# Attention scores copied to SBUF by ScalarE, maxima taken there by an accumulating VectorE operation

## The chip, the cores and the metric

The kernel runs on one core of one Trainium2 chip. Its time is device microseconds (us) of that core; a run is one execution, and the figure given for a kernel is the median of its runs. The chip's engines have names of their own in the rows: PE is TensorE (matmuls; PEld its weight loads), DVE is VectorE, ACT is ScalarE, POOL is GpSimd, SP is SyncE, which here only issues DMAs.

## The reference, cut to what matters

The computation is one layer of a small language model on 4 sequences of 1024 tokens with width 256: a token stage (embedding, 4-head attention, feed-forward), a 16-head attention with contextual position encoding (CoPE), and a routed feed-forward with 8 experts. The change lies in the second:

```python
sim = jnp.einsum('bid,bjd->bij', q, k) * scale
sim = sim + _cope(q, sim, pos_emb)
attn = jax.nn.softmax(sim, axis=-1)
out = jnp.einsum('bij,bjd->bid', attn, v)
```

For each of 4 x 16 heads `sim` has 1024 x 1024 scores. The softmax needs each row's maximum, the exponentials of score minus maximum, and their sum.

## The kernel before

The kernel is a row of stages, one after the other: `token_stage`, `cope_stage`, `verdict_stage`, `general_cope_stage` (skipped by a flag for these inputs), `route_stage`, `expert_stage` and `combine_stage`. The change lies wholly in `cope_stage`.

`cope_stage` goes through 32 pairs of heads (`NPAIR`); a pair has two heads e = 0, 1. For each pair there are 8 query tiles of 128 rows (`T`), so 256 tile numbers n, and for each n and e one tile of scores: 128 rows x 1024 keys, f32, in a PSUM tensor `score[e]` of two banks. There is one such tensor per head and no second set.

The work is ordered by slots `(i, t)`, i the pair and t = 0 to 7. All engines walk the same list of slots, each with its own part of it, in program order, and meet through semaphores:

- **TensorE**, `scores(n)` with n = 8i + t + 1, so one tile ahead of the slot: four matmuls q x k per tile pair (L656), then the position term is added into columns 0 to 159 by an identity matmul of `f` (L659). Then the jobs of `turns(i, t)`: four "T" jobs transpose the exponentials of the slot's own tile into the three shared PSUM tensors `bank` (L670); "PV" multiplies them with the values; "q", "k", "V" are projections for later pairs, "tail" and "tab" give the gates and the tables of the position term (both L730), "bc" spreads reciprocals, "out" is the output projection. `take` waits until the bank's last user has emptied it.
- **ScalarE**, in a slot: copies the four transposed tiles out (`turned_exps`, L799), then `exps(n)`: two exponentials straight from PSUM with minus the maximum as bias and the row sum as accumulator output (L807), then empties the banks of the slot's other jobs: L840 the gates ("tail", slot 5), L850 the tables ("tab", slot 7).
- **VectorE**, in a slot: one part of the position term of the next pairs (`hinge_slot`: mostly chained pairs of L954 and L959 on 128 x up to 2560 elements; in slot 7 the scans L922 and L929 ahead and the first table product L937 behind), with `maxima(n)` between the two parts of it: two `reduce_max` straight from PSUM (L970). Then the slot's small things (reciprocals, L981 normalising, L987 adding rows).

What frees `score[e]` for TensorE's next tile is the exponential of the tile before (`s_exp`), as it is the last reader. The transposes of tile n come behind the scores of n + 1 in TensorE's order. `f` of a pair is ready when VectorE has summed its last hinge in slot 6 of the pair before (`s_f`); TensorE's scores of the next pair wait for that.

Of the kernel before, what the change touches and what calls it, by code (L numbers as in the profile page):

```python
# [8 lines left out]
ALU = mybir.AluOpType  # L9
ACT = mybir.ActivationFunctionType  # L10
AX = mybir.AxisListType.X
ds = bass.ds

P = 128
B, S, D = 4, 1024, 256
R = B * S
T = S // P
# [5 lines left out]
NPAIR = B * H2 // 2  # L23
# [470 lines left out]
def cope_stage(nc, keep, a, saved, turned):  # L494
# [3 lines left out]
    with ExitStack() as ctx:  # L498
        def sb(name, shape, dt=F32):
            return ctx.enter_context(nc.sbuf_tensor(name, shape, dt))  # L500

        def sem(name):
            return ctx.enter_context(nc.semaphore(name))
# [14 lines left out]
        f = [sb(f"f{i}", [P, BLOCKS, 2 * T, PER]) for i in range(2)]  # L518
        tmp = sb("tmp", [P, BLOCKS * 2 * T * PER])
        tab = sb("tab", [P, KIND, 2 * T])  # L520
        seen = sb("seen", [P, 3, NPAIR])
        worst = sb("worst", [P, 4])
        ex = [sb(f"ex{e}", [P, S]) for e in range(2)]
        exT = sb("exT", [P, 2, 2, T, 2 * P])
        nmx, ssum = sb("nmx", [P, 2, T, 2]), sb("ssum", [P, 2, T, 2])
# [12 lines left out]
        s_fa, s_fd = sem("bank_full_for_act"), sem("bank_full_for_dve")  # L538
        s_ra, s_rd = sem("bank_read_by_act"), sem("bank_read_by_dve")
        s_kg, s_kt = sem("gate_keys_ready"), sem("tail_keys_ready")  # L540
        s_S, s_max, s_exp = sem("scores_ready"), sem("minus_max_ready"), sem("exp_ready")
        s_f, s_c, s_scan = sem("hinges_summed"), sem("dve_chain2"), sem("gates_summed")
        s_pv, s_rc, s_rcb, s_nrm = sem("quarter_multiplied"), sem("recips_ready"), sem("recips_spread"), sem("products_normalised")
        s_rev = sem("breach_known")
# [81 lines left out]
        def _(pe):  # L626
# [16 lines left out]
            def scores(n):  # L643

                pair, t = divmod(n, T)
                if t == 0:
                    pe.wait_ge(s_ra, number("k", pair, 1))
                    pe.wait_ge(s_kt, pair + 1)
                    pe.wait_ge(s_f, pair + 1)
                qp, kp, fp = q[pair % 3], k[pair % 3], f[pair % 2]  # L650
                for h in range(2):
                    for e in range(2):
                        at = slice(e * DH, (e + 1) * DH)
                        if n and h == 0:
                            pe.wait_ge(s_exp, 2 * (n - 1) + e + 1)
                        last = nc.tensor.matmul(score[e][:, h * HB:(h + 1) * HB], qp[at, t * P:(t + 1) * P],  # L656
                                                kp[at, h * HB:(h + 1) * HB], start=True, stop=(h == 1))
                for e in range(2):
                    nc.tensor.matmul(score[e][:, 0:TAIL], ident[:, :], fp[:, :, e * T + t, :],  # L659
                                     start=False, stop=True).then_inc(s_S, 1)  # L660
# [96 lines left out]
            for i, t in slots:  # L757
                n = i * T + t + 1
# [21 lines left out]
        @block.scalar  # L780
        def _(act):
            act.wait_ge(s_mix, 1)
            nc.scalar.activation(pmix[:, :], bank[NB - 1][:, 0:TAIL + KIND + 1], ACT.Copy).then_inc(s_pm, 1)
            act.wait_ge(s_pm, 1)
            act.wait_ge(s_set, 2)

            def full(j):
                act.wait_ge(s_fa, info[j][1])
                return bank_of(j)

            def turned_exps(j):

                _, pair, x, _ = j
                t, e, h = x // 4, x // 2 % 2, x % 2
                w = full(j)
                quarter = 4 * pair + t // 2
                if t % 2 == 0 and quarter >= 2:
                    act.wait_ge(s_pv, quarter - 1)
                nc.scalar.activation(exT[:, e, quarter % 2, 4 * h:4 * h + 4, t % 2 * P:(t % 2 + 1) * P],  # L799
                                     w[:, :].rearrange("p (k q) -> p k q", k=4), ACT.Copy).then_inc(s_ra, 1)  # L800

            def exps(n):

                pair, t = divmod(n, T)
                for e in range(2):
                    act.wait_ge(s_max, 2 * n + e + 1)
                    nc.scalar.activation(ex[e][:, :], score[e][:, :], ACT.Exp, bias=nmx[:, pair % 2, t, e:e + 1],  # L807
                                         accum_out=ssum[:, pair % 2, t, e:e + 1]).then_inc(s_exp, 1)

            def keys(j):  # L810

                _, pair, h, _ = j
                w, kp = full(j), k[pair % 3]
                bias = pmix[:, TAIL + KIND:TAIL + KIND + 1]
                if h == 0:
                    if pair:
                        act.wait_ge(s_kt, pair)
                        act.wait_ge(s_ra, number("tail", pair - 1, 5))
                    nc.scalar.activation(kg[:, :], w[:, 0:TAIL], ACT.Copy, scale=DH ** -0.5).then_inc(s_kg, 1)
                    nc.scalar.activation(kp[:, TAIL:HB], w[:, TAIL:HB], ACT.Identity, bias=bias, scale=DH ** -0.5).then_inc(s_ra, 1)  # L820
                else:
                    nc.scalar.activation(kp[:, HB:S], w[:, :], ACT.Identity, bias=bias, scale=DH ** -0.5).then_inc(s_ra, 1)

            def values(j):

                _, pair, h, _ = j
                w = full(j)
                if h == 0 and pair >= 2:
                    act.wait_ge(s_pv, QUARTERS * (pair - 1))
                nc.scalar.activation(v[pair % 2][:, 4 * h:4 * h + 4, :], w[:, :].rearrange("p (t d) -> p t d", t=4), ACT.Copy).then_inc(s_ra, 1)  # L830

            def tail(j):

                _, pair, x, _ = j
                m, e = divmod(x, 2)
                t0, t1 = 3 * m, min(3 * m + 3, T)
                w = full(j)
                if x == 0 and pair:
                    act.wait_ge(s_scan, pair)
                nc.scalar.activation(gate[:, e * T + t0:e * T + t1, :], w[:, 0:(t1 - t0) * TAIL].rearrange("p (t c) -> p t c", t=t1 - t0),  # L840
                                     ACT.Tanh, scale=0.5).then_inc(s_ra, 1)

            def table(j):

                _, pair, x, _ = j
                m, e = divmod(x, 2)
                w = full(j)
                if x == 0 and pair:
                    act.wait_ge(s_f, pair)
                nc.scalar.activation(tab[:, :, e * T + 4 * m:e * T + 4 * m + 4],  # L850
                                     w[:, 0:4 * KIND].rearrange("p (t c) -> p c t", t=4), ACT.Copy).then_inc(s_ra, 1)

            def recips(pair, h):
                act.wait_ge(s_rc, 2 * pair + h + 1)
                nc.scalar.activation(rcb[:, :, :].rearrange("p t (e d) -> p t e d", e=2),
                                     rc[:, :, :].rearrange("p t (e o) -> p t e o", o=1).to_broadcast([P, HALF_TILES, 2, DH]),
                                     ACT.Copy).then_inc(s_rcb, 1)

            def spread(j):

                _, pair, h, _ = j
                w = full(j)
                if 2 * pair + h:
                    act.wait_ge(s_nrm, 2 * pair + h)
                nc.scalar.activation(rcT[:, :], w[:, :], ACT.Copy).then_inc(s_ra, 1)

            for i, t in slots:
                jobs = [j for j in turns(i, t) if j[3] == "act"]
                for j in jobs:
                    if j[0] == "T":  # L870
                        turned_exps(j)
                n = i * T + t + 1
                if 0 <= n < NPAIR * T:
                    exps(n)
                if t == 0 and 0 <= i - 1 < NPAIR:
                    recips(i - 1, 1)
                if t == 4 and 0 <= i < NPAIR:
                    recips(i, 0)
                for j in jobs:
                    kind, pair, x, _ = j  # L880
                    if kind == "q":
                        nc.scalar.activation(q[pair % 3][:, x * HB:(x + 1) * HB], full(j)[:, :], ACT.Copy).then_inc(s_ra, 1)
                    elif kind == "k":
                        keys(j)
                    elif kind == "V":
                        values(j)
                    elif kind == "tail":
                        tail(j)
                    elif kind == "tab":
                        table(j)  # L890
                    elif kind == "bc":
                        spread(j)
# [12 lines left out]
        def _(dve):  # L905
# [59 lines left out]
            def maxima(n):  # L965

                pair, t = divmod(n, T)
                for e in range(2):
                    dve.wait_ge(s_S, 2 * n + e + 1)
                    nc.vector.reduce_max(nmx[:, pair % 2, t, e:e + 1], score[e][:, :], AX, negate=True).then_inc(s_max, 1)  # L970

            def recips(pair, h):
                dve.wait_ge(s_exp, 2 * (T * pair + HALF_TILES * (h + 1)))
# [679 lines left out]
```

## Time and profile before

| | us |
|---|---|
| median of 3 runs | 5363.17 |
| lowest, highest | 5362.46, 5367.25 |
| the profiled execution's own time | 5363.4 |
| its span, first to last instruction | 5361.8 |
| VectorE busy in the span | 3941.3 (74%) |
| TensorE busy (matmul) | 3810.0 (71%) |
| ScalarE busy | 1786.6 (33%) |
| GpSimd busy | 187.9 (4%) |
| mean granted TensorE clock | 0.842 |

Busy shares are means over the whole span, over stages that have different limits. The token stage takes the first part of it, the attention stage runs from there to about 4580 us, and the experts come behind. A matmul's recorded end is modelled. A duration of VectorE and ScalarE has an end part that lies over the start of the next instruction, so the distance of two starts, where nothing waits, is somewhat less than the duration.

### The profile page before, as it was taken

To read this page: it belongs to the slowest core of one execution; us is meant where nothing else is said; L and a number is where in the kernel's file an instruction comes from. 1 tells how busy PE (TensorE), PEld (TensorE's weight loads), DVE (VectorE), ACT (ScalarE), POOL (GpSimd) and SP (SyncE) were. 2 spreads that over 40 slices of the span, in tenths; PEclk is the share of its full clock that TensorE was granted. 3 is DMA by queue.
4 is the path that set the end of the run, shared out by engine and by line. 5 is a ranking of instruction groups with operands and counts; after the bars stand their busy time and mean duration, and the time that the engine had idled before them with its cause. 6 is when DMAs were issued, how large, how long until landed. Compare 5 with 4: busy or idle time off the path is not lost. (4 is left out here: it accounts for less than half of the span.)

```text
span 5361.8 us, 49729 instructions
## 1 busy us (share of the span) xinstructions
PE 3810.0 (71%) x19144; PEld 2383.4 (44%) x19144; DVE 3941.3 (74%) x3444; ACT 1786.6 (33%) x3268; POOL 187.9 (4%) x212
## 2 busy tenths in 40 slices
PE   7668653777777777777777777777777778429992
PEld 2323322445545444444444444444544445316662
DVE  3443438999999999999999999999999996400102
ACT  3323311333433334333333433333433334201110
POOL 2000000000000000000000000000000000040004
PEclk9889876888888888888888888888888888569996
DMA  1000010000000000000000000000000000031213
GB/s 50 8 8 0 8 50 7 5 7 6 5 12 5 5 6 8 5 5 13 5 6 7 6 5 5 12 5 6 8 4 5 5 3 3 4 106 63 71 62 102
DMA packets 86500, 93.54 MB, mean 17 GB/s; under 512 B 19936, under 2 KB 75040, under 8 KB 86304
## 3 DMA queue, kind: packets, MB, share of 16 engines
q1 hardware_dynamic: 76448, 61.45, 3.7%
q0 software_dynamic: 9856, 29.37, 1.7%
q8 instruction: 136, 2.23, 0.2%
q14 instruction: 60, 0.49, 0.0%
HBM read 61.43 MB, written 29.36 MB: 17 GB/s over the span
## 5 line engine op out<-in xcount | busy, mean ns | idle before, releaser
L959 DVE TENSOR_TENSOR f<-f,tmp 128x2480 f32<-128x2480 f32 (+21 forms) x736 | 1189.2, 1616 | 25.2
L954 DVE SCALAR_TENSOR_TENSOR tmp<-p,tab 128x2480 f32<-128x2480 f32 (+21 forms) x736 | 1177.0, 1599 | 12.6
L656 PE MATMUL score<-k,q 64*128 64x512 f32 x2048 | 804.6, 817 | 401.0 <-ACT ex L807 244.6
L799 ACT ACTIVATE exT<-bank 128x512 f32<-128x512 f32 x1024 | 541.6, 603 | 1223.3 <-PE bank L670 1223.2
L807 ACT ACTIVATE ex<-score,nmx 128x1024 f32<-128x1024 f32 x512 | 570.4, 1118 | 941.1 <-DVE nmx L970 941.1
L670 PE MATMUL bank<-ident,ex 128*128 128x128 f32 x4096 | 572.5, 293 | 159.1 <-DVE rows L987 159.1
L970 DVE TENSOR_REDUCE nmx<-score 128x1 f32<-128x1024 f32 x512 | 603.2, 1219 | 49.5 <-PE score L659 41.8
L656 PEld LDWEIGHTS score<-k,q 64*128 64x128 f32 x2048 | 302.0, 249 | 718.7 <-ACT ex L807 373.3
L670 PEld LDWEIGHTS bank<-ident,ex 128*128 128x128 f32 x4096 | 509.6, 152 | 191.7 <-issue 165.9
L684 PE MATMUL pv<-exT,values 128*64 128x256 f32 x4096 | 470.3, 382 | 1.2 <-ACT exT L799 0.7
L684 PEld LDWEIGHTS pv<-exT,values 128*64 128x64 f32 x4096 | 285.1, 137 | 150.5 <-ACT exT L799 23.2
L1542 DVE COPY y<-py 128x512 f32<-128x512 f32 x32 | 22.1, 692 | 436.9 <-PE py L1513 436.9
L730 PE MATMUL bank<-kgate,q 64*128 64x160 f32 x1024 | 140.9, 422 | 221.9 <-ACT gate L840 211.4
L346 PE MATMUL score<-qT,kT 128*128 128x512 f32 x512 | 240.7, 608 | 74.0 <-ACT probs L269 70.9
L190 DVE TENSOR_REDUCE nmx<-score 128x1 f32<-128x1024 f32 x128 | 156.6, 1224 | 183.7 <-PE score L346 183.7
L659 PEld LDWEIGHTS score<-f,ident 128*128 128x128 f32 x1024 | 163.4, 207 | 253.3 <-issue 253.3
L730 PE MATMUL bank<-pmix,q 64*128 64x96 f32 x1024 | 102.0, 357 | 236.0 <-ACT tab L850 225.0
L697 PE MATMUL bank<-hT,wqk 128*128 128x512 f32 x512 | 264.6, 665 | 2.3 <-DMA wqk<-in_L_attn_Wkv 2.3
L659 PE MATMUL score<-f,ident 128*128 128x160 f32 x1024 | 228.9, 349 | 0.0
L1504 PE MATMUL ph<-xT,w 128*128 128x512 f32 x512 | 223.8, 598 | 6.6 <-DVE xT L1537 6.6
L1513 PE MATMUL py<-w,hT 128*128 128x256 f32 x1024 | 223.2, 380 | 5.5 <-ACT hT L1527 5.5
L269 ACT ACTIVATE probs<-score,nmx 128x1024 f32<-128x1024 f32 x128 | 142.5, 1113 | 250.8 <-DVE nmx L190 133.9
(155 smaller groups left out, 3504.7 us busy)
## 6 DMA issues: line engine op xcount, KB each, us to landing
w<-in_L_ffn_w SPq DMA_DIRECT2D x16, 1024.0 KB, 11.0
x<-sorted_rows SPq DMA_DIRECT2D x8, 1024.0 KB, 6.2
sorted_results<-y POOLq DMA_DIRECT2D x8, 1024.0 KB, 11.1
turned_rows<-hT SPq DMA_DIRECT2D x4, 1024.0 KB, 4.3
saved_rows<-rows SPq DMA_DIRECT2D x1, 4096.0 KB, 14.0
hT<-turned_rows SPq DMA_DIRECT2D x4, 1024.0 KB, 5.7
wqk<-in_L_attn_Wq SPq DMA_DIRECT2D x32, 128.0 KB, 2.3
wqk<-in_L_attn_Wkv SPq DMA_DIRECT2D x32, 128.0 KB, 2.3
```

The lines of the kernel that those rows point to most:

```text
L346: last = nc.tensor.matmul(score[k % 2][:, n * HB:(n + 1) * HB], kT[:, h, t * P:(t + 1) * P], qT[:, h // 2, n * HB:(n + 1) * HB], start=Tru ...
L656: last = nc.tensor.matmul(score[e][:, h * HB:(h + 1) * HB], qp[at, t * P:(t + 1) * P], kp[at, h * HB:(h + 1) * HB], start=True, stop=(h == 1))
L659: nc.tensor.matmul(score[e][:, 0:TAIL], ident[:, :], fp[:, :, e * T + t, :], start=False, stop=True).then_inc(s_S, 1)
L670: last = nc.tensor.transpose(w[:, i * P:(i + 1) * P], ex[e][:, kt * P:(kt + 1) * P], ident[:, :])
L684: last = nc.tensor.matmul(pv[at, half], v[pair % 2][:, kt, at], exT[:, e, c % 2, kt, :], start=(kt == 0), stop=(kt == T - 1))
L697: last = nc.tensor.matmul(w[:, :], wqk[:, 0 if kind == "q" else 1, c, :], hT[b % 2][:, c, h * HB:(h + 1) * HB], start=(c == 0), stop=(c == ...
L730: last = nc.tensor.matmul(ws[e][:, i * width:(i + 1) * width], q[pair % 3][at, t * P:(t + 1) * P], right, start=True, stop=True)
L799: nc.scalar.activation(exT[:, e, quarter % 2, 4 * h:4 * h + 4, t % 2 * P:(t % 2 + 1) * P], w[:, :].rearrange("p (k q) -> p k q", k=4), ACT ...
L807: nc.scalar.activation(ex[e][:, :], score[e][:, :], ACT.Exp, bias=nmx[:, pair % 2, t, e:e + 1], accum_out=ssum[:, pair % 2, t, e:e + 1]).t ...
L954: chain.link(nc.vector.scalar_tensor_tensor(line.rearrange("p (c r) -> p c r", r=PER), p2[:, a0:a1, :, :].rearrange("p a t r -> p (a t) r" ...
L959: last = nc.vector.tensor_tensor(part, part, line, ALU.add)
L970: nc.vector.reduce_max(nmx[:, pair % 2, t, e:e + 1], score[e][:, :], AX, negate=True).then_inc(s_max, 1)
```

## The change

In `cope_stage` alone. ScalarE copies each tile of scores from PSUM to a new SBUF tensor `sx[e]` at the head of its slot, before the transposed tiles are emptied. VectorE no longer reduces the PSUM tensor: one `tensor_scalar` with an accumulator output multiplies the copy by -1 in place and accumulates the minimum, which is minus the maximum of the scores. The exponential reads the negated copy from SBUF with scale -1. TensorE's next scores wait for the copy (`s_cp`) and no longer for the exponential.

```diff
+        sx = [sb(f"sx{e}", [P, S]) for e in range(2)]
...
                         if n and h == 0:
-                            pe.wait_ge(s_exp, 2 * (n - 1) + e + 1)
+                            pe.wait_ge(s_cp, 2 * (n - 1) + e + 1)
...
+            def copies(n):
+
+                for e in range(2):
+                    act.wait_ge(s_S, 2 * n + e + 1)
+                    if n:
+                        act.wait_ge(s_exp, 2 * (n - 1) + e + 1)
+                    nc.scalar.activation(sx[e][:, :], score[e][:, :], ACT.Copy).then_inc(s_cp, 1)
+
             def exps(n):
...
                     act.wait_ge(s_max, 2 * n + e + 1)
-                    nc.scalar.activation(ex[e][:, :], score[e][:, :], ACT.Exp, bias=nmx[:, pair % 2, t, e:e + 1],
+                    nc.scalar.activation(ex[e][:, :], sx[e][:, :], ACT.Exp, bias=nmx[:, pair % 2, t, e:e + 1], scale=-1.0,
                                          accum_out=ssum[:, pair % 2, t, e:e + 1]).then_inc(s_exp, 1)
...
                 jobs = [j for j in turns(i, t) if j[3] == "act"]
+                n = i * T + t + 1
+                if 0 <= n < NPAIR * T:
+                    copies(n)
                 for j in jobs:
                     if j[0] == "T":
                         turned_exps(j)
-                n = i * T + t + 1
                 if 0 <= n < NPAIR * T:
                     exps(n)
...
                 for e in range(2):
-                    dve.wait_ge(s_S, 2 * n + e + 1)
-                    nc.vector.reduce_max(nmx[:, pair % 2, t, e:e + 1], score[e][:, :], AX, negate=True).then_inc(s_max, 1)
+                    dve.wait_ge(s_cp, 2 * n + e + 1)
+                    nc.vector.tensor_scalar(sx[e][:, :], sx[e][:, :], -1.0, None, ALU.mult, ALU.min,
+                                            accum_out=nmx[:, pair % 2, t, e:e + 1]).then_inc(s_max, 1)
```

## Rows read from the trace of the kernel before

**Rows 1.** page, part 1, and VectorE's strip of part 2.

```profile
PE 3810.0 (71%) x19144; PEld 2383.4 (44%) x19144; DVE 3941.3 (74%) x3444; ACT 1786.6 (33%) x3268; POOL 187.9 (4%) x212
...
DVE  3443438999999999999999999999999996400102
```

**Rows 2.** stretch, its length, busy PE, PEld, DVE, ACT, POOL, clock, DMA.

```profile
909.70:4581.00 3671.30, 2723.38 (x15428) 1769.61 (x15428) 3407.22 (x2446) 1428.99 (x2692) 23.05 (x30) 0.85 0.02 6
```

**Rows 3.** VectorE groups, 1200 to 4500 us, with idle before and its releaser.

```profile
L970 DVE TENSOR_REDUCE nmx<-score 128x1 f32<-128x1024 f32 x458 | 539.5, 1219 | 17.7 <-PE score L659 10.7
...
L937 DVE SCALAR_TENSOR_TENSOR f<-p,tab 128x2560 f32<-128x2560 f32 x28 | 79.1, 2826 | 131.4 <-ACT tab L850 131.4
```

**Rows 4.** VectorE in order of time: start us, us, line, idle before.

```profile
2498.91 2.35 DVE L970 TENSOR_REDUCE nmx<-score 128x1 f32<-128x1024 f32 x2
2501.19 1.31 DVE L954 SCALAR_TENSOR_TENSOR tmp<-p,tab 128x1120 f32<-128x1120 f32 x1
...
2511.59 2.36 DVE L970 TENSOR_REDUCE nmx<-score 128x1 f32<-128x1024 f32 x2 [0.30 <-PE score L659]
...
2531.17 2.36 DVE L970 TENSOR_REDUCE nmx<-score 128x1 f32<-128x1024 f32 x2
2538.22 2.83 DVE L937 SCALAR_TENSOR_TENSOR f<-p,tab 128x2560 f32<-128x2560 f32 x1 [4.69 <-ACT tab L850]
...
2602.88 2.36 DVE L970 TENSOR_REDUCE nmx<-score 128x1 f32<-128x1024 f32 x2
```

**Rows 5.** TensorE in order of time, the same stretch.

```profile
2503.60 1.97 PE L730 MATMUL bank<-kgate,q 64*128 64x160 f32 x12 [6.13 <-ACT gate L840]
...
2507.48 3.52 PE L656 MATMUL score<-k,q 64*128 64x512 f32 x8
...
2596.93 1.99 PE L656 MATMUL score<-k,q 64*128 64x512 f32 x8
2598.85 0.81 PE L659 MATMUL score<-f,ident 128*128 128x160 f32 x4
```

**Rows 6.** ScalarE in order of time, from the last exponential of slot 7.

```profile
2533.56 1.11 ACT L807 ACTIVATE ex<-score,nmx 128x1024 f32<-128x1024 f32 x1
...
2534.66 0.86 ACT L850 ACTIVATE tab<-bank 128x384 f32<-128x384 f32 x2
2537.31 0.87 ACT L850 ACTIVATE tab<-bank 128x384 f32<-128x384 f32 x2 [1.79 <-PE bank L730]
```

**Rows 7.** VectorE groups by form, whole kernel, mean ns after the busy time.

```profile
L922 DVE TENSOR_TENSOR_SCAN tmp<-carry,gate 128x1280 f32<-128x1280 bf16 x64 | 177.1, 2810 | 38.1 <-ACT gate L840 38.0
...
L954 DVE SCALAR_TENSOR_TENSOR tmp<-p,tab 128x1040 f32<-128x1040 f32 x32 | 39.7, 1241 | 1.1
...
L64 DVE TENSOR_SCALAR x<-x,mv,rstd 128x256 f32<-128x256 f32 x64 | 21.4, 409 | 0.3
...
L945 DVE TENSOR_REDUCE seen<-tmp 128x1 f32<-128x320 f32 x32 | 15.6, 486 | 0.0
L1570 DVE SCALAR_TENSOR_TENSOR rows<-got,weight,rows 128x256 f32<-128x256 f32 x32 | 15.5, 485 | 1.1
...
L1341 DVE COPY normed<-n 128x2048 f32 x4 | 4.9, 1226 | 0.5
...
L1350 DVE MATCH_VALUE_LOAD best_i<-best,logit 128x8 f32 x32 | 2.3, 73 | 0.0
```

**Rows 8.** ScalarE groups by form, whole kernel.

```profile
L807 ACT ACTIVATION_READ_ACCUMULATOR ex<-score,nmx 128x1 f32 x512 | 102.0, 199 | 0.0
...
L855 ACT ACTIVATE rcb<-rc 128x512 f32<-128x512 f32 x64 | 39.7, 620 | 0.0
...
L865 ACT ACTIVATE rcT<-bank 128x512 f32<-128x512 f32 x64 | 37.7, 589 | 3.8 <-PE bank L741 3.8
...
L276 ACT ACTIVATE xT<-zp 128x1024 f32<-128x1024 f32 x8 | 8.1, 1018 | 67.1 <-PE zp L354 67.1
```

**Rows 9.** line L970, 4480 to 4600 us: what its engine sat idle for, times.

```profile
  PE score L659: 34.2, 8
```

More of the change, by code:

```diff
@@ L540, in cope_stage @@
         s_kg, s_kt = sem("gate_keys_ready"), sem("tail_keys_ready")
-        s_S, s_max, s_exp = sem("scores_ready"), sem("minus_max_ready"), sem("exp_ready")
+        s_S, s_cp, s_max, s_exp = sem("scores_ready"), sem("scores_copied"), sem("minus_max_ready"), sem("exp_ready")
         s_f, s_c, s_scan = sem("hinges_summed"), sem("dve_chain2"), sem("gates_summed")
```

## The prediction, made before the changed kernel was run

> **What bounds the kernel now.** I read the page's busy shares first, and its strip of forty slices: VectorE is at 74% over the span, but at nines from slice 8 to slice 33 [rows 1]. The reader is to see a stage there that VectorE holds alone. The view of busy time by stretch says it in numbers: from the first maximum to the end of the stage, 3671 us, VectorE is busy 3407 us (93%), TensorE 2723 (74%), ScalarE 1429 (39%) [rows 2]. Next, what ends VectorE's idle time in the steady part: of 3300 us it waits 131.4 us in 28 waits for ScalarE's tables, and 17.7 us ahead of the maxima, nearly all else is nothing [rows 3]. So each us that VectorE is given or spared in its own instructions counts fully, and a wait of VectorE counts fully; ScalarE has room, but only where VectorE doesn't wait for it. A pair takes some 115 us (3671 over 32 pairs), and VectorE's order of time shows two waits in it: 0.30 us for the scores of slot 6 and 4.69 us for the tables (2511.59, 2538.22) [rows 4].
>
> **The vector operation.** Removed: 512 reductions of 128x1024 from PSUM at 1219 ns [rows 3]. Added: 512 passes over 1024 elements from SBUF to SBUF with a running minimum, and whatever it takes to hand the accumulator out. Neither stands in the trace, so I bound them.
> The pass: an SBUF operation with one result per element takes 1241 ns for 1040 elements (L954) [rows 7]. Two reductions, 320 elements in 486 ns (from SBUF) and 1024 in 1219, give 1.041 ns per element (L945, L970) [rows 3, 7], so that 1024 elements cost 1241 - 16 x 1.04 = 1224 ns, 5 ns more than what goes. There is a faster rate in the trace: a copy of 2048 elements SBUF to SBUF in 1226 ns is half of that per element (L1341) [rows 7], and plain `tensor_scalar` seems to have it too (256 elements and two per-partition scalars in 409 ns, where the two-input form with one such scalar takes 485) (L64, L1570) [rows 7]. But no row in which a value runs along the elements has it: the SBUF reduction goes at one element per 1.04 ns, and the scan takes 2810 ns for 1280, twice slower (L945, L922) [rows 7]. The new pass carries a running minimum, so I take the rate of the reduction, and keep the others as rivals.
> The Trainium skill says of this in "SBUF — State Buffer", section "Who interferes with whom", that `tensor_scalar` can enter the two-port modes, but not in the form that also writes out its accumulator. By that the pass is the slow one; no row here shows the form. Against it, "VectorE: DVE Perf Modes", section "The perf-mode tier table", puts `tensor_scalar` on f32 in SBUF at 2x and `tensor_reduce` at 1x, and reads like a reason for this change; taken so, the result would be the third case below.
> Handing the accumulator out: ScalarE shows it as an instruction of its own, 199 ns each (L807) [rows 8]; the small state instruction of VectorE that is nearest takes 73 ns (L1350) [rows 7]. I take 75 ns, by the row of the same engine; the ends are 0 (it lies under the next start) and 199.
> Per maximum +5 + 75 = 80 ns, x 512 = **+41 us** (ends +3 and +104).
>
> **The copy.** 512 copies of 1024 elements from PSUM on ScalarE, 1018 ns each (L276) [rows 8], are 521 us more for an engine with 2242 us free in the stage [rows 2]. They cost only where VectorE then waits, as its maximum now needs scores and copy. By slots:
> - *Slot 6.* VectorE already waits 0.30 us: the scores start at 2507.48, right behind the gate matmuls, which went in turn with ScalarE's emptying, and that came behind the exponentials of slot 5 [rows 4, 5]. The old wait for the exponential isn't what holds these scores, so nothing comes earlier. The copy lies between: +1.02, with the hand-over 1.05 us. Its second copy lies beside the first maximum. 31 pairs have a full slot 6: +33 us. Ends: the score matmuls take 3.52 us here and 1.99 at 2596.93 [rows 5]; were they fast here, the wait would shrink by 1.5 and its old part be gone too: -0.3 x 31 = -9 us. The other end is a second slot of this kind, +62.
> - *Slot 4*, the next tightest. Scores end at 2599.66 (2598.85 + 0.81) [rows 5], VectorE comes at 2602.88 [rows 4]. Two copies end by about 2601.7: hidden, with 1.2 us to spare, more for the first.
> - *Slot 7.* The copies stand before the transposed tiles, and the exponentials here wait for the maximum at 2531.17, which lies behind the scans, 19.6 us after that of slot 6 [rows 4]: two copies more have room there. Hidden. The tables' wait: maximum's end, second exponential at 2533.56, two tables, TensorE, two tables [rows 6], then L937 at 2538.22. That chain begins at VectorE's own maximum and neither copy nor the looser wait lies on it; it stays, as does its 4.69.
> - In the other slots the next maximum is further off than slot 4's, and TensorE's scores come no later than before; hidden. What the cover is worth: each slot where it fails costs up to 1.05 x 31 us.
>
> **The exponential from SBUF.** The nearest pair of rows: a copy of 512 elements takes 620 ns from SBUF and 589 from PSUM (L855, L865) [rows 8], so up to +31 ns; the first also spreads its input, so I take 20. Two exponentials lie on the chain of slot 6 and one on that of slot 7: 3 x 0.02 x 31 = +2 us (ends 0 and 3).
>
> **The looser wait.** TensorE's scores no longer wait for the exponential. In the steady part they come earlier than anybody needs them. Only in the last pair, where VectorE has no hinges left, does VectorE wait for scores: 34.2 us in 8 waits [rows 9]. There the scores may now run beside maximum and exponentials, but the copy comes in: I take 1 us per slot, **-8 us** (ends +5, -12).
>
> **Sum.** Against the profiled execution's own time 5363.4 (the runs' median is 5363.17, the same): +41 + 33 + 2 - 8 = +68, so **5431 us**.
>
> **The rivals.**
> 1. *Forecast:* rate of the reduction, small read-out, a wait at slot 6. 0.62.
> 2. *The same, dearer:* the read-out costs what ScalarE's does, and a second slot waits. +104 + 62 + 2 - 8 = +160: 5523. For it: ScalarE's row; against: VectorE's small instructions are short. 0.15.
> 3. *The other side, the double rate.* The pass takes 1226 - 1024 x 0.52 = 692 ns, with read-out 767, so 452 less per maximum: -231 us. Then ScalarE, with exponential and read-out at some 1.13 us apart (second exponential at 2533.56, tables at 2534.66 [rows 6] give 1.10), falls behind the maxima, and both waits, slots 6 and 7, grow by 0.4: (1.05 + 0.8) x 31 = +57. With +2 - 8: 5183. For it: the plain form's rate; against: no running value in the trace goes so. It decides as soon as the pass is under about 1.09 us, where the saving pays for the wait. 0.14.
> 4. *No difference:* read-out hidden, slot 6's scores at their fast rate. +3 - 9 + 2 - 8: 5351 to 5370. 0.05.
> 5. *The rate of the scan,* 2.2 ns per element: +1.1 us x 512, near 5950. One row speaks for it, the reduction against. 0.04.
>
> **How the numbers follow.** The time is the first case's. Its own range is 5390 to 5475. With the second case and the upper part of the fourth, 5370 to 5530 holds about 0.8; the third and fifth lie outside. Taking 0.2% (11 us) as what a measurement can tell from no change: faster 0.15, same 0.05, slower 0.80.
>
> **What would show it.** The group of L970's successor: one instruction near 1.22 us with a short one behind it (about 0.69 us is case 3, over 2 us case 5). In the view of waits, VectorE's idle time ahead of the maxima, released by ScalarE's copy, once per pair with about 1.35 us and nowhere else in the steady part; more places are case 2. The wait for the tables at 4.7 us. ScalarE busy 521 us more. The two starts of a pair of maxima 2.4 us apart to the next hinge, instead of 2.28 (2498.91, 2501.19) [rows 4]. Wrong would be above all a faster pass, or a pair that takes no longer than before.

## The result, and the profile after

The changed kernel takes 5386.18 us (median of 5 runs, 5384.59 to 5392.05) against 5363.17 for the kernel before, measured beside it (5 runs). The ratio is 1.0045 with a 95% interval of 1.0034 to 1.0056: 23 us slower. That is inside the range of the prediction (5370 to 5530), on the side that it gave 0.80, but under the 5390 at which the forecast case's own range begins, and a third of the 68 us that it forecast.

The page of the kernel after, its busy times and the three groups that the change touches (against the busy times in [rows 1]):

```profile
PE 3742.5 (70%) x19144; PEld 2342.8 (44%) x19144; DVE 3945.4 (73%) x3956; ACT 2258.0 (42%) x3780; POOL 186.7 (3%) x212
...
L816 ACT ACTIVATE ex<-sx,nmx 128x1024 f32<-128x1024 f32 x512 | 587.1, 1151 | 849.2 <-DVE sx L981 849.2
...
L809 ACT ACTIVATE sx<-score 128x1024 f32<-128x1024 f32 x512 | 495.6, 1022 | 644.2 <-PE score L660 644.2
...
L981 DVE TENSOR_SCALAR_CACHE_REDUCE sx<-sx 128x1024 f32<-128x1024 f32 x512 | 604.2, 1218 | 74.2 <-ACT sx L809 66.7
```

The exponential's group on the page of the kernel before:

```profile
L807 ACT ACTIVATE ex<-score,nmx 128x1024 f32<-128x1024 f32 x512 | 570.4, 1118 | 941.1 <-DVE nmx L970 941.1
```

ScalarE is busy 471 us more (2258.0 against 1786.6) and not the 521 foretold from 512 durations: the copies take 1022 ns each, but their group is busy 495.6 us in all, as the durations lie partly over one another. TensorE is busy 68 us less, VectorE 4 us more (3945.4 against 3941.3). That last number is the first surprise: the new operation is hardly dearer than the old. What VectorE does 1200 to 4500 us into the span, with the idle time ahead of each group, beside [rows 3]:

```profile
L981 DVE TENSOR_SCALAR_CACHE_REDUCE sx<-sx 128x1024 f32<-128x1024 f32 x452 | 533.4, 1218 | 42.5 <-ACT sx L809 35.7
...
L948 DVE SCALAR_TENSOR_TENSOR f<-p,tab 128x2560 f32<-128x2560 f32 x28 | 79.1, 2825 | 132.3 <-ACT tab L859 132.3
...
L981 DVE DVE_READ_ACCUMULATOR sx<-sx 128x1 f32 x452 | 37.6, 83 | 0.0
```

The pass takes 1218 ns in place of the reduction's 1219, and there is an instruction of its own behind it that reads the accumulator out, 83 ns. The idle time ahead of the maxima has grown from 17.7 us to 42.5 in this stretch, and its releaser is now the copy. The wait for the tables is what it was. The same slots as in [rows 4], in order of time, from slot 5 to slot 7:

```profile
2515.34 1.22 DVE L981 TENSOR_SCALAR_CACHE_REDUCE sx<-sx 128x1024 f32<-128x1024 f32 x1
2516.48 0.08 DVE L981 DVE_READ_ACCUMULATOR sx<-sx 128x1 f32 x1
2516.48 1.22 DVE L981 TENSOR_SCALAR_CACHE_REDUCE sx<-sx 128x1024 f32<-128x1024 f32 x1
2517.62 0.08 DVE L981 DVE_READ_ACCUMULATOR sx<-sx 128x1 f32 x1
2517.62 1.32 DVE L965 SCALAR_TENSOR_TENSOR tmp<-p,tab 128x1120 f32<-128x1120 f32 x1
...
2529.62 1.22 DVE L981 TENSOR_SCALAR_CACHE_REDUCE sx<-sx 128x1024 f32<-128x1024 f32 x1 [1.90 <-ACT sx L809]
...
2556.31 2.82 DVE L948 SCALAR_TENSOR_TENSOR f<-p,tab 128x2560 f32<-128x2560 f32 x1 [4.73 <-ACT tab L859]
```

ScalarE and TensorE between the exponentials of slot 5 and the copy of slot 6, in order of time:

```profile
2517.75 1.14 ACT L816 ACTIVATE ex<-sx,nmx 128x1024 f32<-128x1024 f32 x1
2519.36 1.02 ACT L849 ACTIVATE gate<-bank 128x480 f32<-128x480 f32 x2
...
2524.20 0.77 ACT L849 ACTIVATE gate<-bank 128x320 f32<-128x320 f32 x2 [1.12 <-PE bank L731]
2528.47 1.94 ACT L809 ACTIVATE sx<-score 128x1024 f32<-128x1024 f32 x2 [3.51 <-PE score L660]
```

```profile
2522.76 1.44 PE L731 MATMUL bank<-kgate,q 64*128 64x160 f32 x8 [0.72 <-ACT gate L849]
2523.95 3.65 PE L657 MATMUL score<-k,q 64*128 64x512 f32 x8
2527.54 1.33 PE L660 MATMUL score<-f,ident 128*128 128x160 f32 x4
```

The reader is to see two things. The read-out starts at 2516.48, and so does the next pass: its 0.08 us lie beside that pass, not ahead of it. From the first start to the next hinge a pair of maxima takes 2.28 us (2515.34 to 2517.62), as before. And ahead of slot 6's maximum VectorE now waits 1.90 us for the copy, where it waited 0.30 for the scores: ScalarE empties the gates behind the exponentials, TensorE's scores follow the gate matmuls, and the copy follows the scores. This pair shows the longest such wait. Before, the wait was about 0.3 us in 25 of the 31 pairs; now three lengths repeat from pair to pair, 1.90, about 1.24 and 0.69 us. The score matmuls ahead of them, 3.52 us before, take 3.65, 3.35 and 2.80 (at 2523.95, 2290.19 and 2407.36). TensorE's mean granted clock over them was 0.53 before, and 0.50, 0.55 and 0.67 in these three.

To say where the 21.2 us between the two profiled spans (5361.8 and 5383.0) lie, I cut each trace at four events: the first maximum of the attention stage, the last hinge (`f<-f,tmp 128x160`) of the last pair, the verdict stage's reduction, and the cast that ends the route stage's VectorE work. The view of busy time by stretch for two of these pieces, after and then before (columns as in [rows 2]):

```profile
910.58:4530.11 3619.53, 2597.26 (x14992) 1694.21 (x14992) 3383.73 (x2905) 1844.46 (x3112) 22.20 (x30) 0.85 0.02 6
4611.68:4706.96 95.28, 33.85 (x196) 31.12 (x196) 54.72 (x275) 21.85 (x32) 0.79 (x5) 0.58 0.01 1
```

```profile
909.74:4493.73 3583.99, 2647.29 (x14992) 1721.27 (x14992) 3379.57 (x2409) 1389.25 (x2618) 23.05 (x30) 0.85 0.02 6
4581.50:4685.31 103.81, 42.38 (x196) 39.68 (x196) 54.73 (x274) 21.82 (x32) 0.79 (x5) 0.52 0.01 1
```

| piece | before | after | difference |
|---|---|---|---|
| start to first maximum | 909.7 | 910.6 | +0.8 |
| steady part, 31 pairs with hinges | 3584.0 | 3619.5 | +35.5 |
| last pair | 87.8 | 81.6 | -6.2 |
| route stage | 103.8 | 95.3 | -8.5 |
| the rest | 676.5 | 676.0 | -0.5 |

In the steady part, VectorE's waits are, before and after (us in total, times, longest):

```profile
DVE f L937 <- ACT tab L850: 145.5, 31, 4.7
DVE nmx L970 <- PE score L659: 7.6, 25, 0.3
```

```profile
DVE f L948 <- ACT tab L859: 146.5, 31, 4.7
DVE sx L981 <- ACT sx L809: 38.2, 30, 1.9
```

38.2 - 7.6 = 30.6 us of added wait, 146.5 - 145.5 = 1.0 for the tables and 3383.73 - 3379.57 = 4.2 us of added VectorE work make 35.8, against 35.5 measured, so the sum closes. What it doesn't show is whether the copy's place is the cause of the wait, what the looser wait of TensorE is worth, and why a stage that the change doesn't touch is 8.5 us shorter.

### The profile page after: what moved, and what is told of

Read it like the earlier page. It is cut to its first block and busy times, and to the rows that moved or that the text cites. A ratio compares the mean times of both kernels' runs of the same rounds, so it can differ in the third digit from the quotient of the medians.

```text
span 5383.0 us, 51263 instructions
## 1 busy us (share of the span) xinstructions
PE 3742.5 (70%) x19144; PEld 2342.8 (44%) x19144; DVE 3945.4 (73%) x3956; ACT 2258.0 (42%) x3780; POOL 186.7 (3%) x212
## 5 line engine op out<-in xcount | busy, mean ns | idle before, releaser
L970 DVE TENSOR_TENSOR f<-f,tmp 128x2480 f32<-128x2480 f32 (+21 forms) x736 | 1189.2, 1616 | 25.3
L671 PE MATMUL bank<-ident,ex 128*128 128x128 f32 x4096 | 639.0, 306 | 594.8 <-ACT exT L800 250.8
L816 ACT ACTIVATE ex<-sx,nmx 128x1024 f32<-128x1024 f32 x512 | 587.1, 1151 | 849.2 <-DVE sx L981 849.2
L671 PEld LDWEIGHTS bank<-ident,ex 128*128 128x128 f32 x4096 | 530.6, 158 | 677.7 <-issue 522.9
L809 ACT ACTIVATE sx<-score 128x1024 f32<-128x1024 f32 x512 | 495.6, 1022 | 644.2 <-PE score L660 644.2
L657 PE MATMUL score<-k,q 64*128 64x512 f32 x2048 | 615.3, 725 | 154.3 <-DVE f L970 154.3
L981 DVE TENSOR_SCALAR_CACHE_REDUCE sx<-sx 128x1024 f32<-128x1024 f32 x512 | 604.2, 1218 | 74.2 <-ACT sx L809 66.7
L685 PE MATMUL pv<-exT,values 128*64 128x256 f32 x4096 | 511.1, 406 | 4.8 <-DVE prod L993 2.9
L657 PEld LDWEIGHTS score<-k,q 64*128 64x128 f32 x2048 | 220.8, 222 | 373.6 <-issue 366.2
L685 PEld LDWEIGHTS pv<-exT,values 128*64 128x64 f32 x4096 | 305.9, 146 | 177.9 <-issue 41.2
L190 DVE TENSOR_REDUCE nmx<-score 128x1 f32<-128x1024 f32 x128 | 156.6, 1224 | 183.7 <-PE score L346 183.7
```

What stands on the lines that cost most here:

```text
L671: last = nc.tensor.transpose(w[:, i * P:(i + 1) * P], ex[e][:, kt * P:(kt + 1) * P], ident[:, :])
L685: last = nc.tensor.matmul(pv[at, half], v[pair % 2][:, kt, at], exT[:, e, c % 2, kt, :], start=(kt == 0), stop=(kt == T - 1))
L809: nc.scalar.activation(sx[e][:, :], score[e][:, :], ACT.Copy).then_inc(s_cp, 1)
L816: nc.scalar.activation(ex[e][:, :], sx[e][:, :], ACT.Exp, bias=nmx[:, pair % 2, t, e:e + 1], scale=-1.0, accum_out=ssum[:, pair % 2, t, e: ...
L970: last = nc.vector.tensor_tensor(part, part, line, ALU.add)
L981: nc.vector.tensor_scalar(sx[e][:, :], sx[e][:, :], -1.0, None, ALU.mult, ALU.min, accum_out=nmx[:, pair % 2, t, e:e + 1]).then_inc(s_max, 1)
```

## The experiments

All were run beside the kernel before. The pieces are those of the table above, from each kernel's own profiled execution (one each, while the median is of all its runs); the wait is VectorE's idle time ahead of its maxima in the steady part.

| kernel | median us | steady | last pair | route | wait |
|---|---|---|---|---|---|
| before | 5363.2 | 3584.0 | 87.8 | 103.8 | 7.6 |
| the change | 5386.2 | 3619.5 | 81.6 | 95.3 | 38.2 |
| e1, reduction on the copy | 5380.5 | 3611.1 | 81.0 | 101.5 | 36.6 |
| e2, VectorE empties PSUM | 5342.3 | 3587.5 | 72.2 | 95.1 | 2.2 |
| e3, no copy in slot 6 | 5355.9 | 3584.5 | 80.1 | 101.3 | 0.9 |
| e4, no accumulation | 5144.2 | 3375.5 | 81.1 | 101.4 | 40.2 |
| e5, old wait of TensorE | 5403.2 | 3619.5 | 96.4 | 101.5 | 38.2 |
| e7, gates ahead | 5349.8 | 3582.2 | 81.8 | 106.2 | 0.0 |
| e8, before, shifted | 5367.2 | 3583.9 | 93.8 | 101.2 | 7.8 |
| e6, e2 with tables ahead | 5207.5 | 3447.6 | 71.2 | 103.7 | 13.3 |
| e9, e2 with both ahead | 5191.3 | 3434.9 | 72.2 | 106.2 | 0.0 |
| e10, before with tables ahead | 5216.3 | 3436.5 | 83.4 | 106.1 | 10.5 |
| e11, the change with both ahead | 5212.7 | 3440.6 | 81.2 | 101.3 | 0.0 |

**The old reduction, on the copy (e1).** The exponentials read the copy with scale 1, as it isn't negated.

```diff
-                    nc.vector.tensor_scalar(sx[e][:, :], sx[e][:, :], -1.0, None, ALU.mult, ALU.min,
-                                            accum_out=nmx[:, pair % 2, t, e:e + 1]).then_inc(s_max, 1)
+                    nc.vector.reduce_max(nmx[:, pair % 2, t, e:e + 1], sx[e][:, :], AX, negate=True).then_inc(s_max, 1)
```

> The changed kernel, but VectorE takes the maximum of the SBUF copy with the old reduce_max, so there is no accumulator read-out; exponentials read the copy with scale 1. Theory A (from the trace after): the read-out lies wholly under the next instruction (starts 1.14 us apart, as with the reduction), so nothing changes: 5384 us within 5, a pair of maxima 2.28 to 2.29 us from first start to the next hinge. Rival B (the prediction's term): the read-out costs 75 ns x 512 = 38 us and something else gave that back: 5348.

Measured: 5380.52 (5379.08 to 5387.14), ratio to before 1.0034 [1.0021, 1.0048]. The steady part is 8.4 us shorter than the change's, 1.6 of it less wait; the route stage is 6.2 longer, which hides most of that in the total. The pair of maxima and the hinge behind it, in order of time:

```profile
2488.12 2.34 DVE L981 TENSOR_REDUCE nmx<-sx 128x1 f32<-128x1024 f32 x2
2490.38 1.98 DVE L965 SCALAR_TENSOR_TENSOR tmp<-p,tab 128x1760 f32<-128x1760 f32 x1
```

2.26 us for a pair. So pass, write-back and read-out together cost (8.4 - 1.6) / 496 = 14 ns per maximum (the steady part has 496 of the 512) over a reduction of the same SBUF tile: theory A within its 5 us, and far from the 75 ns of rival B.

**VectorE empties PSUM itself (e2).** No copies on ScalarE:

```diff
-                            pe.wait_ge(s_cp, 2 * (n - 1) + e + 1)
+                            pe.wait_ge(s_max, 2 * (n - 1) + e + 1)
...
-                    dve.wait_ge(s_cp, 2 * n + e + 1)
-                    nc.vector.tensor_scalar(sx[e][:, :], sx[e][:, :], -1.0, None, ALU.mult, ALU.min,
+                    dve.wait_ge(s_S, 2 * n + e + 1)
+                    if n:
+                        dve.wait_ge(s_exp, 2 * (n - 1) + e + 1)
+                    nc.vector.tensor_scalar(sx[e][:, :], score[e][:, :], -1.0, None, ALU.mult, ALU.min,
```

> The accumulating operation of the changed kernel reads the scores from PSUM and writes the negated copy to SBUF itself; ScalarE makes no copies, exponentials read the copy, TensorE's next scores wait for the maximum. Theory A: all that made the change slower is the copy that lies between scores and maximum in slot 6 (31 us), so with 2.29 us for a pair of maxima the steady part is as before, +2 to +4 for the exponential from SBUF, and the last pair gains some 5: 5350 to 5365. Rival B: the accumulating operation is itself dearer than the reduction (read-out 75 ns, or slower from PSUM): 5400 or more.

Measured: 5342.32, ratio 0.9955 [0.9942, 0.9969], 21 us faster than before and 8 below what theory A had as its lowest. Its groups on VectorE, and the wait in the last pair:

```profile
L981 DVE TENSOR_SCALAR_CACHE_REDUCE sx<-score 128x1024 f32<-128x1024 f32 x512 | 606.5, 1222 | 33.7 <-PE score L660 24.2
```

```profile
  PE score L660: 22.0, 6
```

The same operation from PSUM takes 1222 ns, against 1218 from SBUF: reading PSUM costs it 4 ns. Both write to SBUF; a destination in PSUM was not tried. The steady part is 3.5 us longer than before, as expected; what I had too small was the last pair, 15.6 us shorter than before and not 5: TensorE may start the next scores as soon as the maximum has read the old ones, and no copy lies in between (22.0 us of waits there against 34.2 [rows 9]). The other miss is the route stage, again 8.7 shorter.

**No copy in slot 6 alone (e3).** VectorE reads PSUM for one tile number in eight:

```diff
+        def by_act(n):
+            return n % T != T - 1
...
-                if 0 <= n < NPAIR * T:
+                if 0 <= n < NPAIR * T and by_act(n):
                     copies(n)
...
+                    nc.vector.tensor_scalar(sx[e][:, :], (sx if by_act(n) else score)[e][:, :], -1.0, None, ALU.mult, ALU.min,
```

> The changed kernel, but in slot 6 of each pair (32 of 256 tile numbers) VectorE's accumulating operation reads the scores from PSUM and ScalarE makes no copy; all other tiles as in the change. Theory A: the added wait sits in slot 6 alone, so 31 us go: 5355 within 6, VectorE's idle ahead of its maxima in the steady part back to about 8 us from 38. Rival C: with 520 us more on ScalarE the copies are late in general and the wait moves to slot 4 or another: 5372 or more, with idle ahead of the maxima released by the copy still over 20 us.

Measured: 5355.93 (11 runs, 5343.66 to 5360.24), ratio 0.9982 [0.9973, 0.9991]. What ends VectorE's waits in its steady part:

```profile
DVE f L957 <- ACT tab L868: 146.5, 31, 4.7
DVE sx L994 <- PE score L669: 0.9, 6, 0.2
```

Seven eighths of the copies are still there, ScalarE still is busy 1790 us in the steady part, and the wait is gone (0.9 us). The wait belongs to one slot and not to ScalarE's load. Rival C falls. The runs of this kernel spread over 17 us, so the place rests on the steady part and its wait more than on the median.

**The gates ahead of the exponentials (e7).** All copies stay; ScalarE only does slot 5 in another order:

```diff
+                late = t not in (5,)
+                if late and 0 <= n < NPAIR * T:
+                    exps(n)
...
                     elif kind == "bc":
                         spread(j)
+                if not late and 0 <= n < NPAIR * T:
+                    exps(n)
```

> The changed kernel, copies in all slots, but in slot 5 ScalarE empties the banks of the gates before its two exponentials, not behind them. Theory A: slot 6's wait is a chain exponentials, gates, scores, copy; with the gates ahead the scores of slot 6 start some 4 us earlier and the copy is hidden: 31 us go, 5355 within 7, as in the run without a copy in slot 6. Rival B: the exponentials are then late, and a wait comes up elsewhere: 5372 or more.

Measured: 5349.76 (10 runs), ratio 0.9979 [0.9970, 0.9989]. ScalarE in slot 5, in order of time:

```profile
2501.36 0.65 ACT L874 ACTIVATE rcT<-bank 128x512 f32<-128x512 f32 x1
2502.75 1.03 ACT L849 ACTIVATE gate<-bank 128x480 f32<-128x480 f32 x2 [0.74 <-PE bank L731]
...
2506.08 0.77 ACT L849 ACTIVATE gate<-bank 128x320 f32<-128x320 f32 x2 [0.50 <-PE bank L731]
2506.74 1.15 ACT L816 ACTIVATE ex<-sx,nmx 128x1024 f32<-128x1024 f32 x1
...
2509.00 1.93 ACT L809 ACTIVATE sx<-score 128x1024 f32<-128x1024 f32 x2
```

The gates are emptied by 2506.8, the exponentials come behind, and the copies of slot 6 at 2509.00, right behind them. TensorE's last position term for these scores started at 2507.73 and took 0.83 us, so the copies wait for ScalarE's own work and no longer for the scores. VectorE waits for no maximum in the steady part. So the wait is a chain: exponentials of slot 5, gates in turn with TensorE, scores, copy; it goes if either end of it is taken off (e3, e7). The ten runs lie in two groups, 5347.7 to 5351.0 and 5359.2 to 5360.0; the profiled one is of the upper. More on that below.

**TensorE's old wait kept (e5).**

```diff
-                            pe.wait_ge(s_cp, 2 * (n - 1) + e + 1)
+                            pe.wait_ge(s_exp, 2 * (n - 1) + e + 1)
```

> The changed kernel with one part undone: TensorE's next scores wait for the exponential again (as before the change), not for the copy. Theory A: in the steady part nothing needs the scores earlier, so the 32 pairs take what they take in the change; in the last pair, where the loop over scores, copy, maximum and exponential is closed, each of 8 slots loses what the looser wait gave, about 1.5 to 2 us: 5396 to 5408. Rival B: the looser wait is also needed in the steady part, since the copy has made the way from exponential to maximum longer; then slots 0 to 2 show idle ahead of the maxima and it is above 5420. Rival C: it is worth nothing: 5386.

Measured: 5403.16, ratio 1.0076 [1.0062, 1.0090]: 17 us slower than the change. The steady part is the same to 0.1 us; the last pair takes 96.4 in place of 81.6. VectorE's idle time ahead of the maxima of the last pair, with the old wait and in the change:

```profile
  ACT sx L809: 43.1, 8
```

```profile
  ACT sx L809: 28.5, 7
```

The looser wait is worth 14.8 us, all in the last pair, where no hinge covers the loop. Theory A holds, rivals B and C fall.

**The accumulation left out (e4).** The maximum is not taken and the bias of the exponentials is zero, set once ahead of the stage, so the result is not a guarded softmax:

```diff
-                    nc.vector.tensor_scalar(sx[e][:, :], sx[e][:, :], -1.0, None, ALU.mult, ALU.min,
-                                            accum_out=nmx[:, pair % 2, t, e:e + 1]).then_inc(s_max, 1)
+                    nc.vector.tensor_scalar(sx[e][:, :], sx[e][:, :], -1.0, None, ALU.mult).then_inc(s_max, 1)
```

> The changed kernel with the accumulation left out: VectorE multiplies the copy by -1 with plain tensor_scalar and takes no maximum; the bias of the exponentials is zero (the result is not a guarded softmax). It prices the double rate of the third rival of the prediction. Theory A: the plain pass takes about 690 ns, so starts are 0.60 us apart in place of 1.14, 512 x 0.54 = 276 us go, of which waits for ScalarE in slots 6 and 7 give back 2 x 0.5 x 31 = 31: 5140 within 25. Rival D: VectorE is not alone the bound of the stage, and more than half comes back as waits: above 5250. Rival E: the plain form has no double rate on 1024 elements: 5384.

Measured: 5144.23, ratio 0.9588 [0.9574, 0.9603]. The pass and the waits of the steady part:

```profile
L982 DVE TENSOR_SCALAR sx<-sx 128x1024 f32<-128x1024 f32 x512 | 334.8, 690 | 84.9 <-ACT sx L809 73.1
```

```profile
DVE f L949 <- ACT tab L859: 162.9, 31, 5.3
DVE sx L982 <- ACT sx L809: 40.2, 30, 3.0
```

The plain form takes 690 ns for the same 1024 elements, the accumulating one 1218: the double rate is there, and the accumulator output is what gives it up. The steady part is 244 us shorter; VectorE's work fell by 266.6 (3383.7 to 3117.1) and 18.4 came back as waits (31 were expected); 4 of the difference stay unexplained. That also prices the bound: some nine tenths of what VectorE is spared reach the time.

**The kernel before, shifted (e8).** One memset of 128x6144 in the verdict stage:

```diff
+            nc.vector.memset(pad[:, :], 0.0)
             dve.wait_ge(s_line, 1)
```

> The kernel before, with one VectorE memset of 128x6144 f32 (some 6.4 us) put into the verdict stage, ahead of the route stage; all else is as before. Theory A: the route stage, whose small matmuls ran at the lower clock before the change and partly at the higher one after it, depends in its time on the moment at which it starts, not on the change: its length moves away from 103.8 us by 2 us or more, and the total is not 5369.6 (5363.2 + 6.4) but 5360 to 5368. Rival B: its length is a property of what the stages ahead did: it stays at 103.8 and the total is 5369.6 within 1.5.

Measured: 5367.20 (10 runs, 5364.29 to 5370.15), ratio 1.0007 [0.9998, 1.0017]. The memset took 5.18 us and not 6.4, and the piece that holds it grew by 6.0, so rival B would give 5369.1 over the 5363.1 measured beside it, and the median is 1.9 below that. The route stage takes 101.2 us in place of 103.8, little more than theory A's threshold of 2. In the profiled execution the first maximum, too, came 2.5 us earlier (907.2), in a part that this edit doesn't touch. So the numbers lie inside theory A, but they don't show it: one execution can differ from another by that much without any edit, as e7 and e9 show below.

The length of 103.8 is one of several. TensorE's 32 small matmuls, the third of four such bursts of the route stage, before (with the transposes ahead of them), in the change, and in e7:

```profile
4638.37 3.67 PE L1408 MATMUL work<-ident,n 128*128 128x128 f32 x16 [12.32 <-DVE n L64]
4642.72 6.99 PE L1415 MATMUL plog<-rw,nT 128*128 128x8 f32 x32 [0.69 <-ACT nT L1393]
```

```profile
4669.31 4.39 PE L1427 MATMUL plog<-rw,nT 128*128 128x8 f32 x32 [0.69 <-ACT nT L1405]
```

```profile
4640.01 6.99 PE L1430 MATMUL plog<-rw,nT 128*128 128x8 f32 x32 [0.69 <-ACT nT L1408]
```

The same 32 matmuls take 6.99 us or 4.39. TensorE idles 12.32 us ahead of such a burst's transposes in the kernel before. In the stretches above the mean granted clock of this stage is 0.52 before (nearly all of it at the lower of its two levels, 1.2 GHz) and 0.58 in the change. Over the thirteen profiled kernels, which have the same instructions in it, the stage takes 95 us (twice), 101 (six times), 104 (twice) or 106 (three times), at a mean granted clock of 0.58 to 0.59, 0.53 to 0.54, 0.52 and 0.50 to 0.51: the longer, the lower the clock. The length doesn't go with what was changed: with the same copies and waits, e1 and the change differ by 6. e7's two groups of runs, 11 us apart, are one program, and 11 us is the distance from 95 to 106; but only one execution of it was profiled, so that its other group is this stage too is argued and not shown. e9's four runs lie the same way, three at 5191 to 5192 and the profiled one, with 106.2 in this stage, at 5202.8. What decides the length in a given execution stays open.

**A version that beats both.** The largest wait of the kernel before, of the change and of e2 is the same: 4.7 us in 31 pairs, since ScalarE empties the tables behind the exponentials of slot 7. Emptied ahead of them, as the gates in e7 (`late = t not in (7,)`), on top of e2:

> The kernel in which VectorE empties PSUM itself (no copies on ScalarE), and in slot 7 ScalarE empties the four table banks before its two exponentials, not behind them. Theory A: VectorE's largest wait, 4.7 us in each of 31 pairs for the tables, is only the place of the tables behind the exponentials; it goes: 5342 - 140 = 5202 within 12. Rival B: the bound then passes to another wait (exponentials late for the transposes, TensorE), and half or more comes back: above 5265.

Measured: 5207.50, ratio 0.9711 [0.9696, 0.9726]. VectorE's wait for the tables is gone; what is left in the steady part:

```profile
DVE sx L984 <- PE score L660: 13.3, 21, 0.8
```

With both slots in the new order (`(5, 7)`), on e2; the 16 us in its expectation count 3.0 us of the last pair's wait with the 13.3 above:

> VectorE empties PSUM itself (no copies on ScalarE), and ScalarE empties both the gates of slot 5 and the tables of slot 7 ahead of the slot's exponentials. Theory A: the steady part has lost the 4.7 us wait already; what is left ahead of the maxima, 16 us, sits behind slot 5's chain and goes too: 5207 - 16 = 5191 within 8. Rival B: the exponentials of slots 5 and 7 are late by now and TensorE's transposes with them: 5207 or more.

Measured: 5191.33 (4 runs, 5190.95 to 5202.78), ratio 0.9676 [0.9660, 0.9692]; this is the fastest kernel that computes the whole softmax. On the kernel before, tables only:

> The kernel before, with the tables of slot 7 emptied ahead of the exponentials and nothing else changed. Theory A: the wait for the tables is independent of who reads the scores: 5363 - 145 + some 10 to 20 for the scores of slot 6 and of the first slots, which here also wait for the exponential: 5218 to 5240. Rival B: the single set of score tensors, freed only by the exponential, becomes the bound once the 4.7 us are gone: 5270 or more.

Measured: 5216.33, ratio 0.9721 [0.9705, 0.9737], 2 us under the lower end of theory A and far from rival B. The steady part takes 3436.5, 147.5 less than before: as much as the wait for the tables, 145.5. On the change, both:

> The changed kernel with all its copies on ScalarE, and with gates and tables emptied ahead of the exponentials. Theory A: the copies are a cost only where a slot leaves VectorE to wait for them; with slot 5's chain gone none does even at the shorter period: 5350 - 140 = 5210 within 12. Rival B: with the shorter period ScalarE's 520 us of copies put slot 7 or slot 0 late and a part of the 145 us stays: above 5235.

Measured: 5212.71, ratio 0.9716 [0.9700, 0.9732]. VectorE waits for no maximum in the steady part, and for the tables 7.1 us in all, in 19 short waits. Once no slot leaves VectorE to wait behind slot 5's chain, the 512 copies on ScalarE cost 6 us against e9 in the steady part (3440.6 against 3434.9), and 9 in the last pair (81.2 against 72.2). The medians lie 21 us apart; e9's profiled execution was its slowest. The order of two slots on ScalarE was worth 173 us to the changed kernel (5386.2 to 5212.7), seven times what the change cost.

## Why the prediction was right in its sign and wrong in its size

1. *The rate of the pass.* Foretold 1224 ns, measured 1218. The reading that a running value goes at the reduction's rate was right, and e4 shows the other side of it, 690 ns for the plain form against the 692 of the third rival (its own figures give 693). By the Trainium skill's "SBUF — State Buffer", section "Who interferes with whom", the form with the accumulator can't enter the two-port modes; the trace agrees, 1218 against 690. The third rival itself, 5183, was not what happened.
2. *The read-out: the step that failed.* I put it at 75 ns x 512 and had 80 ns per maximum in all, +41 us. It takes 83 ns, so its duration was sized well, but it starts together with the next instruction and delays it by next to nothing: 4.2 us of added work in the whole steady part against the reduction from PSUM, 14 ns per maximum against one from SBUF (e1). The prediction named "a pair that takes no longer than before" as a sign of being wrong, and a pair takes 2.28 us as before. I took a duration as a price where only the distance of starts is one. The trace of before had what was needed: two reductions of 1219 ns start and the hinge behind them follows after 2.28 us (2498.91 to 2501.19) [rows 4], so each leaves 80 ns of its end beside the next instruction. A short read-out fits into that. That this is the reason is argued; that it delays next to nothing is shown. I had named this end, 0, and did not take it.
3. *The wait at slot 6.* Foretold 1.05 us x 31 = 33 for the copy; measured 30.6, in 30 waits, released by the copy. Place and cause are shown by e3 and e7. A wait of 1.35 us in each pair was foretold (the old 0.30 and 1.05 for the copy); the waits are 1.90, about 1.24 and 0.69 in turn, 1.27 in the mean. The spread goes with how long the scores take; that it evens out to nearly the foretold sum was not in the prediction, and is luck.
4. *Slot 4, slot 7, the others: hidden.* Right; e3 has 0.9 us of wait in all, so no other slot contributes. The second rival, 5523, had no part of it. What came out is the first case with the read-out of the fourth.
5. *The exponential from SBUF.* 1151 ns against 1118 from PSUM (the pages above); the wait for the tables grew by 1.0 us over 31 pairs, which is one such difference per pair. Foretold +2 in all.
6. *The looser wait.* Foretold -8, measured -6.2, the balance of the copy's +8.6 (e5's last pair, 96.4 against 87.8) and the looser wait's -14.8.
7. *Not foreseen: the route stage,* -8.5 us. It isn't put down to the change, as e1, with the same copies and waits, takes 101.5 there; its cause stays open.

The sum of the prediction was +68. With the read-out at what it cost (+4 in place of +41) it would have been +31; the measured pieces give +21, and +30 without the route stage. That the total came as low as 23 us is in part this stage and no merit of any term.

## What to carry to other kernels

Price an instruction on a saturated engine by the distance between its start and the next one's start, in a row where nothing waits, and not by its duration: short read-outs lie in the shadow of the next instruction. A copy made "to free a bank" or "to spare an engine" costs nothing on an engine with room, except where the bound engine already waits for what it carries; look for those places first. Here they were one slot of each pair and the last pair (9 us even in e11). And before moving work between engines, look at which of the waits that are already there comes from an order alone: here two jobs of ScalarE moved ahead of two exponentials gave 3%, and the change itself touched none of it.

## What the runs showed of the hardware

- On VectorE, `tensor_scalar` on 128x1024 f32, SBUF to SBUF, takes 690 ns plain and 1218 ns with an accumulator output; from PSUM the latter takes 1222. It shows in the trace as TENSOR_SCALAR_CACHE_REDUCE with a DVE_READ_ACCUMULATOR of 83 ns behind it, which starts with the next instruction.
- ScalarE's read-out of the exponential's sum has a recorded 0.19 us, and the next exponential starts 0.09 us after its start (2505.55 and 2505.64 in the trace after):

```profile
2505.55 0.19 ACT L816 ACTIVATION_READ_ACCUMULATOR ex<-sx,nmx 128x1 f32 x1
2505.64 1.14 ACT L816 ACTIVATE ex<-sx,nmx 128x1024 f32<-128x1024 f32 x1
```

- A stage in which TensorE works in short bursts took between 95.1 and 106.2 us with the same instructions, at a mean granted clock of 0.50 to 0.59. In a study of differences under 0.5% such a stage has to be cut out of the comparison first.
